# Expert weights loaded in pieces at another place of the queue, and unread products in TensorE's waits

**Profiler page.** The page is one execution under the profiler, slowest core; times in us unless marked ns, Lnnn a source line. Parts: engine busy times, 40 slices in busy tenths (PEclk is TensorE's granted clock), DMA queues, the critical chain, the costliest instruction groups (busy, mean ns, idle before and its releaser), DMA issues.

```text
span 609.2 us, 15394 instructions
## 1 busy us (share of the span) xinstructions
PE 511.7 (84%) x4361; PEld 478.0 (78%) x4362; DVE 468.3 (77%) x1205; ACT 395.1 (65%) x912; POOL 309.1 (51%) x304
## 2 busy tenths in 40 slices
PE   1779718799997676999988999899999999989990
PEld 1569715677776676999888999898999999989990
DVE  5999986177778679788877878787888888878850
ACT  4998402455556463777666786677787878767850
POOL 5000100017777774788887555544645645563564
PEclk9999859699998578999999999899999999999996
DMA  3920059225874572576655553444454544444533
GB/s 64 288 84 3 1 167 375 95 83 176 245 226 164 142 242 68 135 161 130 114 105 84 86 89 62 71 86 72 70 94 69 84 81 86 69 72 80 84 44 44
DMA packets 58090, 68.44 MB, mean 112 GB/s; under 512 B 12867, under 2 KB 44813, under 8 KB 57918
## 3 DMA queue, kind: packets, MB, share of 16 engines
q0 software_dynamic: 20736, 27.13, 25.2%
q1 hardware_dynamic: 37310, 40.78, 23.7%
HBM read 31.52 MB, written 36.34 MB: 111 GB/s over the span
## 4 chain that ended last, share of the span: by engine, by line
PE 31%; DVE 25%; DMA 16%; issue 15%; POOL 5%; ACT 3%; DVEq 2%; POOLq 1%; ACTq 1%; SPq 0%
DMA out_dram<-arena,y_row 12%; DVE arena L727 5%; PE bank L1243 5%; PE bank L1244 4%; PE bank L1245 4%; PE bank L1175 4%; POOL out_dram L539 3%; DMA out_dram<-arena 2%; PE bank L1260 2%; PE bank L1261 2%; PE bank L1259 2%; PE bank L1193 2%; DVE arena L731 2%; DVE xtl L1014 2%; PE bank L1230 2%
## 5 line engine op out<-in xcount | busy, mean ns | idle before, releaser
L539 POOL DMA_INDIRECT out_dram<-arena,y_row x108 | 180.9, 1675 | 36.1 <-issue 35.5
L644 ACT ACTIVATE hbuf<-bank,b1cur 128x256 f32<-128x256 f32 (+1 forms) x224 | 97.8, 463 | 93.6 <-PE bank L1245 93.6
L1243 PE MATMUL bank<-xth,w1cur 128*128 128x256 f32 (+1 forms) x448 | 132.7, 296 | 27.8 <-DVE xtl L1014 27.5
L512 POOL DMA_INDIRECT routed<-arena,dest x98 | 101.0, 1030 | 87.2 <-DVE dest L865 57.6
L1244 PE MATMUL bank<-xtl,w1cur 128*128 128x256 f32 (+1 forms) x448 | 129.6, 289 | 0.0
L1245 PE MATMUL bank<-xth,w1cur 128*128 128x256 f32 (+1 forms) x448 | 129.5, 289 | 0.0
L1259 PE MATMUL bank<-w2h,hth 128*128 x432 | 125.9, 292 | 0.6 <-DVE htl L1025 0.6
L1260 PE MATMUL bank<-w2l,hth 128*128 x432 | 121.4, 281 | 0.0
L1261 PE MATMUL bank<-w2h,htl 128*128 x432 | 121.4, 281 | 0.0
L1243 PEld LDWEIGHTS bank<-xth,w1cur 128*128 128x128 f32 x448 | 88.8, 198 | 33.4 <-issue 21.9
L1244 PEld LDWEIGHTS bank<-xtl,w1cur 128*128 128x128 f32 x448 | 89.2, 199 | 0.0
(11 more groups left out here) (210 smaller groups left out, 891.6 us busy)
## 6 DMA issues: line engine op xcount, KB each, us to landing
xg<-routed SPq DMA_DIRECT2D x52, 259.0 KB, 2.8
arena<-in_x_dram SPq DMA_DIRECT2D x6, 896.0 KB, 7.4
w2l<-in_L_ffn_W_dram SPq DMA_DIRECT2D x1, 4096.0 KB, 18.7
w1r<-in_L_ffn_W_dram SPq DMA_DIRECT2D x2, 2048.0 KB, 16.0
out_dram<-arena SPq DMA_DIRECT2D x7, 512.0 KB, 6.8
routed<-pad_rows SPq DMA_DIRECT2D x9, 259.0 KB, 3.9
out_dram<-arena SPq DMA_DIRECT2D x6, 384.0 KB, 2.6
out_dram<-arena,y_row POOLq DMA_INDIRECT x108, 4.1
```

The source lines that it names most:

```text
L512: pool.indirect_dma_start(out=routed[:, :], out_offset=bass.IndirectOffsetOnAxis(dest[0:rows, g % RINGS, k, j:j + 1], 0), in_=ring[g % RIN ...
L539: pool.indirect_dma_start(out=out[:, :], out_offset=bass.IndirectOffsetOnAxis(y_row[:, q, h:h + 1], 0), in_=ybuf[:, q % 2, h, :], in_offse ...
L644: act.activation(hbuf[:, b, m, 0:n], bank[2 + 2 * b + m // 2][:, (m % 2) * TILE:(m % 2) * TILE + n], ACT.Gelu, bias=b1cur[:, b, m:m + 1]). ...
L1243: pe.matmul(o, w1cur[:, b, 0, cols], xth[:, b, k, 0:n], start=(k == 0), stop=False)
```

**Starting point.**

| | before |
|---|---|
| median of three runs | 608.89 us |
| profiled execution: its own time, span | 610.87 us, 609.2 us |
| PE busy | 511.7 us, 84% |
| DVE busy | 468.3 us, 77% |
| ACT busy | 395.1 us, 65% |
| granted TensorE clock, mean | 0.932 |

**Reference program.**

```python
deg = zeros(num_nodes).at[dst].add(1.0)                 # 100,000 edges
feats = concatenate([f_deg, f_bet, f_clo, f_eig], -1)   # affine in four functions of deg
x = x + relu(feats @ W1 + b1) @ W2 + b2
xn = layernorm(x)                                       # and once more, with gamma and beta
top_vals, top_idx = top_k(xn @ Wr + br, 2)
for e in range(8):                                      # D 256, H 512
    h = gelu(xn @ W1[e] + b1[e])
    y = y + (h @ W2[e] + b2[e]) * w_full[..., e, None]
return x + y
```

**Patch.** SyncE no longer loads `w1r` in two transfers of 2 MB ahead of group 0's stores. It loads one expert (0.5 MB) at a time, two behind the stores of each of groups 1, 2, 3 and 4. TensorE runs products of the constant `three` with itself (128x128, bf16) into bank 7, which nobody reads: 150 before the first slot, 30 in slot 50, 10 in each slot after it, 50 more in the last, 12 between the transposes of the first two expert blocks and 60 behind them. In slot 50 it first waits until VectorE has read bank 7 for the last tile.

```diff
             sp.wait_ge(S["degree"], 1)
-            for k in range(KD):
-                sp.dma_start(w1r[:, :].rearrange("p (e k h) -> p e k h", e=E, k=KD)[:, :, k, :],
-                             w1[:, k * P:(k + 1) * P, :].rearrange("e p h -> p e h")).then_inc(S["w1_in"], 16)
+
+            def load_w1(first, end):
+                for e in range(first, end):
+                    sp.dma_start(w1r[:, e * EW:(e + 1) * EW].rearrange("p (k h) -> p k h", k=KD),
+                                 w1[e].rearrange("(k p) h -> p k h", p=P)).then_inc(S["w1_in"], 16)
...
                 if g + 2 < GROUPS:
                     sp.wait_ge(S["hid_ps"], GROUP * (g + 1))
                     load_features(g + 2)
+                if 1 <= g <= E // 2:
+                    load_w1(2 * g - 2, 2 * g)
...
+            def keep_warm(count):
+
+                for n in range(count):
+                    pe.matmul(bank[7][:, 0:P], three[:, :], three[:, :], start=True, stop=True)
+
             pe.wait_ge(S["consts"], 1)
             pe.wait_ge(S["bias_moved"], 48)
+            keep_warm(150)
             pe.wait_ge(S["mix_placed"], 6 * 16)
...
                 if 1 <= slot <= TILES:
                     gnn_out(slot - 1)
+                if slot == TILES + 1:
+                    pe.wait_ge(S["x1_ready"], TILES)
+                if slot > TILES:
+                    keep_warm(30 if slot == TILES + 1 else 10)
+                if slot == LAST_SLOT:
+                    keep_warm(50)
...
             turn_x(0, 0, 16)
+            keep_warm(12)
             turn_x(1, 1, 16)
+            keep_warm(60)
```

More of the change, by code:

```diff
@@ L678, in _ @@
             act.wait_ge(S["early_table"], 1)
-            act.wait_ge(S["w1_in"], 16 * KD)
+            act.wait_ge(S["w1_in"], 16 * E)
             for s in range(2):
@@ L1066, in expert_step @@
                     softmax(s + 1, (q + 1) % 4, pairs + (q + 1) // 2)
-            dve.wait_ge(S["w1_in"], 16 * KD)
+            dve.wait_ge(S["w1_in"], 16 * E)
             dve.wait_ge(S["b1_in"], 16 * KH)
```

**Predicted.** It took group 0's first store, sharing DMA engines with 4 MB of expert weights, and the half clock behind it to bound the GNN stage: 5.6 + 4.8 + 1.5 + 1.0 = 12.9 us, less about 1: 608.9 - 12 = 597 us, 592 to 603.

**After the run.** The kernel now needs 1.1% less time.

The changed kernel took 602.19 us, the median of four runs (601.24 to 603.08), beside 608.8 us for the kernel before, now the median of four as well (606.76 to 610.09). The ratio is 0.9894, 95% interval 0.9861 to 0.9928: 1.06% faster, some 6.5 us of 608.8. The profiled execution took 601.53 us, its span is 599.7 us and its mean granted clock 0.97, where it was 0.932.

A forecast was written before the change was run, and what follows sets the result against it.

The forecast's parts named there:

- The first store: GNN stage, group 0: moving the weights gives back TensorE's 5.6 us wait and 4.8 us of half-clock work.
- The first 150 products: Wait for the features: they fit its 14.9 us, and the first two slots run at full clock, 1.5 us.
- The later products: Final logits near 200 us: run warm, the last places come perhaps 1 us sooner.
- the last 72 products: Up to 241 us: VectorE's own chain sets the time, so the other fillers give nothing.
- The cost of the pieces: Groups' DMA traffic: 1 MB of weights a group shares engines with stores, row loads and scatters, costing about 1 us.
- The way to the other side: Pieces delay stores and row loads 3 us in four groups, fillers overrun 4 us: 613 us; chance of slower 0.05.

The follow-up runs named there:

- the two other kernels that had them: All products with the weights not moved, against the kernel before: 607.88 us; the change with its last two weight pieces behind group 5: 596.71 us.
- with the first 150: Weights moved as in the change, only the 150 products before the first slot kept, against the kernel before: 605.94 us, ratio 0.9918.

**Why the prediction was right in direction and too large in size.**

The prediction was 597 us, from 592 to 603; measured were 602.19. The direction held, and the gain was about half of the forecast one: 12 us were forecast and 6.5 measured. In the traces of the two kernels the gain is 7.1 us at the fifth expert block: 10.2 for the first store, 1.6 for the first products and 1.4 for the later ones, less 5.7 for the fourth pair of weight pieces and 0.4 because the first hidden layer started 0.4 us later. Behind the fifth block the expert loop is uneven from execution to execution. (A group's "places" are the products that give its rows their places in the experts' regions, and the "lead" is how much earlier something happens than in the kernel before.)

- **The first store: right, in mechanism and size.** The step was that the 4 MB of expert weights held up group 0's first store, which cost a wait of 5.6 us, and that the half clock behind it cost 4.8. With the weights moved, the way from the output products of the fourth tile to group 0's places fell from 37.21 us (94.40 to 131.61) to 27.02, with the unread products and without them: 10.2 us, where 10.4 were forecast. How it divides into wait and clock wasn't measured. With the products alone and the weights left where they were, TensorE waited 7.9 us there and the kernel took 607.88 us, a ratio of 0.9972.
- **The first 150 products: right.** They were put at 1.5 us, and fitted the wait to within 0.24 us. The first slots, from the first hidden layer to the output products of the fourth tile, fell from 6.26 us to 4.63: 1.6 us. The mean granted clock from 88 to 103 us was 1.00, where it was 0.86. Beside the kernel with the weights moved and no products they gave 2.5 us, since there the clock rose a slot later still (a mean of 0.79).
- **The later products: about right.** They were put at 1 us, at the last places; 0.8 us was read between the places of group 4 and of group 6, and 1.3 in the two other kernels that had them. The times don't resolve it. The first expert block starts 7.0 us behind the last places with them, where it was 6.9, so the last 72 products gave nothing there, as forecast. Up to the fifth block the changed kernel gained another 0.6 us behind its last places, but of the two other kernels with the products one gained 1.0 and one lost 0.6.
- **The cost of the pieces: this failed.** The step was "about 1 us for weight pieces of 1 MB a group that share the engines with stores, row loads and scatters". It cost 5.7 us: the lead was 11.4 us at group 3's places and 5.7 at group 4's. The error was to count the pieces as a small share of the engines' time and not to ask what waits behind each of them. Three pairs of pieces cost nothing that shows: the lead is 11.4 us at the places of groups 0, 1, 2 and 3. The fourth stood ahead of a chain whose slack it used up: the scatters of group 1 must land before the rows of group 6 may be loaded into the same buffer, and VectorE needs those rows soon after. The row load had come 2.6 us behind the issue of the last of these scatters; it now came 7.1 us behind it, took 9.5 us itself, and VectorE waited 5.1 us. TensorE ran dry, and its clock fell to a mean of 0.71 between 170 and 180 us.
- **The way to the other side: a part of it came.** It had each following store and row load held back by 3 us in four groups, and the unread products outlasting their waits by 4 us. Two row loads follow pieces. That of group 5 took 9.3 us to land where it took 6.6 before, and nothing waited for it; that of group 6 made the hole. The unread products ended 0.4 us after VectorE had the first expert block's operands ready. With the last pieces moved on by one group they did outlast their wait, by 4.3 us, most of which was made up by the fifth block.

The main cause of the outcome is thus two things in one move. Taking the 4 MB away from group 0's first store gave 10.2 us and, with the 150 products, put the pipeline 11.4 us ahead; the last 1 MB of them, put ahead of group 6's row load, took 5.7 us back. With only those last two pieces put behind group 5's stores instead, the row load went out at 159.18 us and not at 164.03, the wait was gone, the places of group 4 came at 176.63 us and not at 182.73, and the kernel took 596.71 us, a ratio of 0.9775 to the kernel before against 0.9894 for the change.

The times of the two halves are less clear than their traces. The weights moved with no products gave 0.29%, the products alone 0.28%, and both 1.06%. For the products alone the trace says why: they bring TensorE sooner to a store that is still on its way. The kernel with the weights moved alone was 5.3 us ahead at the fifth block and kept at most 3.4 of it. Its trace shows 2.2 us of that loss at one idle time in the expert loop, which is told below. Whether the unread products, far ahead of that loop, have any part in how it runs was not tested.

The Trainium skill says of this ("DMA: Bandwidth & Descriptors", section "Issuing engines are not separate DMA queues") that transfers started by ScalarE, SyncE or GpSimd all run on the same 16 DMA engines and interleave. The traces agree: the last scatter of group 1, issued by GpSimd, let the row load go 7.1 us later with SyncE's pieces issued 1.5 us ahead of it, and 2.6 us later without them.

**What to carry to other kernels.**

A bulk load that is not needed soon can be free in three places of a queue and cost 5.7 us in the fourth: look at each place for what is issued behind it and how much slack that has, not for the mean DMA share. The place that cost here was a buffer that is given back by one transfer and filled by the next, so that two landings stand in a row. When a change puts a pipeline ahead by a known amount, compare the same landmark of every stage in both traces: the stage where the lead shrinks holds the next wait, and the repair may be one line. Unread products that hold the clock have to be fitted anew when what they wait beside moves.

**What the runs showed of the hardware.**

In the expert loop, whose length should not depend on this change, the profiled executions differ by several microseconds. From the fifth block's transposes to the end of the span it took 360.3 us in the changed kernel, 363.1 with the products alone, 362.6 in the kernel before, 363.8 with the first 150, 364.0 with the last pieces behind group 5, and 366.5 with the weights moved alone. By ten-microsecond stretches from 250 to 580 us the granted clock dips in none, one, two, two, two and three places. The kernel before has this one: TensorE is idle for 2.4 us, and then runs at half clock for some 3.5 us.

```profile
390.00:391.00 1.00, 0.12 (x2) 0.00 (x0) 1.00 (x2) 1.00 (x5) 0.86 (x1) 1.00 0.91 233
391.00:392.00 1.00, 0.00 (x0) 0.00 (x0) 0.96 (x3) 0.95 (x2) 0.93 (x1) 1.00 0.75 111
392.00:393.00 1.00, 0.48 (x3) 0.49 (x4) 0.97 (x3) 0.00 (x0) 0.00 (x0) 0.85 0.57 44
393.00:394.00 1.00, 1.00 (x6) 1.00 (x6) 0.45 (x1) 0.00 (x0) 0.00 (x0) 0.50 0.58 88
...
396.00:397.00 1.00, 1.00 (x10) 1.00 (x10) 0.77 (x1) 0.88 (x2) 0.69 (x2) 0.94 0.79 176
```

The changed kernel has an idle time of 2.0 us at 382 us and no dip behind it:

```profile
382.00:383.00 1.00, 0.06 (x1) 0.00 (x0) 1.00 (x3) 1.00 (x5) 1.00 (x1) 1.00 0.96 149
383.00:384.00 1.00, 0.00 (x0) 0.00 (x0) 0.96 (x3) 0.88 (x1) 0.48 (x1) 1.00 0.31 46
384.00:385.00 1.00, 0.94 (x8) 0.94 (x9) 0.96 (x2) 0.00 (x0) 0.00 (x0) 1.00 1.01 121
```

With the weights moved alone an idle time of 1.9 us, at 439 us, was followed by one (a granted clock of 0.50 from 443 to 446 us). So waits of about 2 us in this loop sometimes halve the clock behind them and sometimes don't.

What an idle time costs together with the dip behind it can be read by following the lead of one trace over another from block to block. The kernel with the weights moved alone is 5.3 us ahead of the kernel before at the fifth block, 4.1 at the transposes at 437.20 us (441.25 before), 1.8 at those at 451.76 (453.57 before), and 1.5 at the end of the span: 2.2 of the 3.8 us lost lie at its dip behind 439 us. In the same way the changed kernel's lead grows from 8.1 us (380.04 against 388.11) to 9.1 (394.02 against 403.13) over the dip of the kernel before that is shown above. These are single traces, and nothing was run to change the dips, so what they do to the medians stays open.
